# The second pair's queries projected pass by pass among the first values of a cross-attention kernel

## The chip, the cores and the metric

The kernel runs on one NeuronCore of a Trainium2 chip. The metric is device microseconds (us) of one execution, as a median over executions. Engines are called by the profile's names: PE is TensorE (PEld its weight loads), ACT is ScalarE, DVE is VectorE, POOL is GpSimd, SP is SyncE, which issues most DMAs here. All engines run their own instruction streams in order, and meet only through semaphores.

## What is computed

One layer of cross-attention in fp32: 2 batches, 512 query rows, 1024 context rows, model width 256, 16 heads of width 64, then a projection, a residual and a layer norm.

```python
qh = (q @ W_qs).reshape(B, Lq, N_HEAD, K_DIM)
kh = (k @ W_ks).reshape(B, k.shape[1], N_HEAD, K_DIM)
vh = (v @ W_vs).reshape(B, v.shape[1], N_HEAD, V_DIM)
attn = softmax(einsum('bqhd,bkhd->bhqk', qh, kh) / temperature)
out = einsum('bhqk,bkhd->bqhd', attn, vh).reshape(B, Lq, N_HEAD * V_DIM)
x = out @ fc_w + fc_b + residual
return (x - mu) * rsqrt(var + LN_EPS) * ln_g + ln_b
```

## The kernel before

Work goes in 16 phases, one for each pair of heads of each batch; phase n needs the queries and keys of pair n. To keep fp32 accuracy with the fast fp32r matmul, every operand is split into a high and a low part, and each product is three passes (`PRODUCTS`, line 26: high times high, high times low, low times high). A projection of 128 output columns over the model width of 256 is therefore three passes of two matmuls, each 128x512.

PSUM has eight banks. Four are the score tiles `st` (two tiles of two banks), one is `heads`, three are `aux` (banks 0, 1 and 2 below). Who uses which bank and in which order is a table made ahead by `uses_in_order` (line 84): it lists uses such as `("q", 1)` or `("v", 0, 2)` with their banks, and from it come `BEFORE` (who held the bank last) and `USE` (the count of `aux_done` at which a use is finished). On PE, `take(key)` (line 507) waits until the former holder of each bank has been emptied. `emptied` (line 279) says by which semaphore: the values by ACT's copy (`v_kept`), the keys of half h of pair n by DVE's low part (`qk_lo` at 3n + 2 + h).

The softmax needs a row maximum ahead of the scores. It comes from "sweeps": high-part scores of 128 queries by 512 keys, two heads, two matmuls, written to an `st` tile. DVE reduces each sweep (`pieces`, line 975). A sweep waits for the piece of the sweep two before it, since the first pair's sweeps alternate between two tiles (line 593).

The change lies in the head of the kernel, before phase 0 starts. There the program of PE is (lines 693 to 707): turn inputs, `project_q(0)`, `project_k(0, 0)`, `project_k(0, 1)`; then four times two sweeps and `project_v(0, j)` (12 matmuls of 128x256 columns, values 2j and 2j + 1); then `project_q(1)`, `max_rows(0)`, `project_k(1, 0)`; then the scores of phase 0 (`begin_scores(0)`, line 606), which wait for `negrow_done`.

DVE's program beside it is (lines 1115 to 1126, not touched by the change):

```python
            k_lo(0, 0)
            pieces(0)
            pieces(1)
            k_lo(0, 1)
            for s in range(2, FIRST):
                pieces(s)
            join_max(0)
            turn_max(0)
            widen_max(0)
            mask_max(0)
            q_lo(1)
```

Its results meet PE twice: `widen_max(0)` releases `max_rows(0)` (a transpose, line 601), and `mask_max(0)`, which reads that transpose, releases the first scores. `turn_max(0)` also releases the DMA by which SP spreads the maxima for the later scores (`spread_max`, line 328).

ACT copies each projection out of PSUM in the order of its own list: `keep_v(0, 0..3)`, `q_hi(1)`, `k_hi(1, 0)`. Bank 2 of `aux` is used by `("k", 0, 1)`, then by `("q", 1)`. Values 0 and 2 use bank 0, values 1 and 3 bank 1, the maxima bank 0, and the first key projection of pair 1 uses `heads`.

Of the kernel before, what the change touches and what calls it, by code (L numbers as in the profile page):

```python
# [11 lines left out]
B, LQ, LK, D = 2, 512, 1024, 256  # L12
HEADS, DH = 16, 64
CC = D // P
PAIRS = HEADS // 2
PHASES = B * PAIRS
QT = LQ // P
# [8 lines left out]
PRODUCTS = ((0, 0), (0, 1), (1, 0))  # L26
TURNS = CC + 2 * CC
LEFT, RIGHT, EXTRA, SINGLE, HEADS = (1, 0), (1, 2), (0, 1), (2,), (3,)
# [12 lines left out]
def prepares(n):  # L41

    return n + 2 if n + 2 < PHASES else None


def asks(n):

    return n + 3 if n + 3 < PHASES else None


def values_of(n):

    return n // 2 + 1 if n // 2 + 1 < GROUPS else None


def turned_in(n):


    return n if 2 <= n < TURNS else None
# [24 lines left out]
def uses_in_order():  # L84

    order = [(("turn", 0, g), (g % 3,)) for g in range(QT)]
    order += [(("q", 0), (1,)), (("turn", 0, 4), (2,)), (("turn", 0, 5), (0,))]
    order += [(("k", 0, 0), HEADS), (("k", 0, 1), (2,))]
    order += [(("v", 0, j), (j % 2,)) for j in range(QT)]
    order += [(("q", 1), (2,)), (("max", 0), (0,)), (("k", 1, 0), HEADS)]  # L90
    for n in range(PHASES):
        def swept(place, r, banks, n=n):
            return [(("sweep", s), banks) for s in SWEEP_PLAN[n, place, r]]

        order += swept("left", 0, LEFT) + swept("right", 0, RIGHT)
        if n == 0:
            extra = swept("extra", 0, RIGHT)
            order += [(("k", 1, 1), (0,)), extra[0], (("q", 2), HEADS), (("k", 2, 0), (0,)), extra[1],
                      (("k", 2, 1), HEADS)]
        elif prepares(n):  # L100
            order += [(("k", n + 2, 0), HEADS), (("k", n + 2, 1), (0,))]
        order += swept("left", 1, RIGHT if prepares(n) else LEFT)
        order += swept("right", 1, RIGHT) + swept("extra", 1, EXTRA)
        if n:
            order += [(("den", n - 1), SINGLE)]
        order += swept("left", 2, LEFT) + swept("right", 2, RIGHT)
        left, right = LEFT, RIGHT
        if n == 0:
            order += [(("q", 3), (0,)), (("v", 1, 0), (1,)), (("v", 1, 1), SINGLE)]
        elif n == 1:  # L110
            order += [(("q", 4), (0,)), (("turn", 1, 0), SINGLE), (("v", 1, 2), (1,)), (("turn", 1, 1), (0,)),
                      (("v", 1, 3), SINGLE)]
        elif turned_in(n) is not None:
            g, j = values_of(n), 2 * (n % 2)
            order += [(("q", n + 3), (0,)), (("turn", 1, turned_in(n)), SINGLE), (("v", g, j), (1,)),
                      (("v", g, j + 1), (0,)), (("out", n - 2, 0), SINGLE), (("out", n - 2, 1), (1,))]
            left, right = LEFT_TURN, RIGHT_TURN
        elif asks(n):
            g, j = values_of(n), 2 * (n % 2)
            order += [(("q", n + 3), (0,)), (("v", g, j), (1,)), (("out", n - 2, 0), SINGLE),  # L120
                      (("out", n - 2, 1), (0,)), (("v", g, j + 1), (1,))]
            left, right = LEFT_LATE, RIGHT_LATE
        else:
            if values_of(n):
                order += [(("v", values_of(n), 2 * (n % 2)), (0,))]
            if n == PENULT - 1:
                order += [(("max", PENULT), SINGLE)]
            if values_of(n):
                order += [(("v", values_of(n), 2 * (n % 2) + 1), (1,))]
            if n < LAST:  # L130
                order += [(("out", n - 2, 0), (0,)), (("out", n - 2, 1), SINGLE if n < PENULT else (1,))]
        if n == PENULT:
            order += [(("max", LAST), SINGLE)]
        order += swept("left", 3, left) + swept("right", 3, right) + swept("extra", 3, EXTRA)
    return order + [(("den", LAST), SINGLE)] + [(("row", t), ()) for t in range(QT)]


ORDER = uses_in_order()
PLACE = dict(ORDER)
USE = {key: i for i, key in enumerate(key for key, _ in ORDER if key[0] != "sweep")}  # L140
# [14 lines left out]
def build(nc, x, ctx_in, W_qs, W_ks, W_vs, fc_w, fc_b, ln_g, ln_b, out):  # L155
    stack = ExitStack()
    with stack:
        def sb(name, shape, dt=F32):
            return stack.enter_context(nc.sbuf_tensor(name, shape, dt))
# [4 lines left out]
        def sem(name):  # L164
            return stack.enter_context(nc.semaphore(name))

        xT = [sb(f"xT_{part}", [P, CC, B * LQ], F32R) for part in ("hi", "lo")]
# [11 lines left out]
        q = [[sb(f"q{s}_{part}", [P, LQ], F32R) for part in ("hi", "lo")] for s in range(4)]  # L179
        k = [[sb(f"k{s}_{part}", [P, LK], F32R) for part in ("hi", "lo")] for s in range(3)]  # L180
        v = [sb(f"v{s}", [P, KT, 2 * P]) for s in range(2)]
# [32 lines left out]
        def bank(key):  # L214
            at = PLACE[key]
            if at == HEADS:
                return heads
            return aux[:, at[0] * 512:(at[0] + 1) * 512]
# [24 lines left out]
        aux_done = sem("aux_done")  # L243
# [22 lines left out]
        def projected(key):  # L266

            return USE["k", key[1], 1] + 1 if key[0] == "k" and key[1] > 2 else USE[key] + 1
# [10 lines left out]
        def emptied(key, at=0):  # L279


            kind, n = key[0], key[1]
            return {
                "turn": lambda: (turned_lo, TURNS * n + key[2] + 1),
                "q": lambda: (qk_lo, 3 * n + 1),
                "k": lambda: (qk_lo, 3 * n + 2 + key[2]),
                "v": lambda: (v_kept, QT * n + key[2] + 1),
                "den": lambda: (den_kept, n + 1),
                "out": lambda: (y_done, 2 * n + key[2] + 1),
                "max": lambda: (negrow_done, ROWS[n] + 1),  # L290
                "sweep": lambda: (piece_done, 2 * n + 1 + at),
            }[kind]()
# [213 lines left out]
        def _(eng):  # L506
            def take(key):

                for other, at in BEFORE[key]:
                    eng.wait_ge(*emptied(other, at))  # L510
                return bank(key)
# [12 lines left out]
                                               ident[:, :])  # L524
                last.then_inc(aux_done, 1)

            def project(key, which, acts, at):
                to = take(key)
                n = key[1]
                for i, (a, b) in enumerate(PRODUCTS):  # L530
                    for c in range(CC):
                        last = nc.tensor.matmul(to[:, :], wqk[n % 2][a][:, which, c, :], acts[b][:, c, at:at + 512],  # L532
                                                start=(i == 0 and c == 0),
                                                stop=(i == len(PRODUCTS) - 1 and c == CC - 1))
                last.then_inc(aux_done, 1)

            def project_q(n):
                eng.wait_ge(wqk_split, n + 1)
                eng.wait_ge(turned_lo, TURNS * (n // PAIRS) + CC)
                project(("q", n), 0, xT, n // PAIRS * LQ)  # L540

            def project_k(n, half):
                eng.wait_ge(turned_lo, TURNS * (n // PAIRS) + CC + CC * (half + 1))
# [57 lines left out]
            def max_rows(n):  # L601
                to = take(("max", n))
                eng.wait_ge(wide_done, ROWS[n] + 1)
                nc.tensor.transpose(to[:, 0:P], negmax_wide[:, :], ident[:, :]).then_inc(aux_done, 1)
# [96 lines left out]
            for j in range(QT):  # L701
                sweep(2 * j)
                sweep(2 * j + 1)
                project_v(0, j)
            project_q(1)
            max_rows(0)
            project_k(1, 0)

# [91 lines left out]
        def _(eng):  # L800
# [10 lines left out]
            def q_hi(n):  # L811
                eng.wait_ge(aux_done, projected(("q", n)))
                nc.scalar.activation(q[n % 4][0][:, :], bank(("q", n))[:, :], ACT.Copy, scale=SCALE).then_inc(qk_hi, 1)

            def k_hi(n, half):
                key = ("k", n, half)
                eng.wait_ge(aux_done, projected(key))
                nc.scalar.activation(k[n % 3][0][:, half * 512:(half + 1) * 512], bank(key)[:, :], ACT.Copy) \
                    .then_inc(qk_hi, 1)

            def keep_v(g, j):
                key = ("v", g, j)
                eng.wait_ge(aux_done, USE[key] + 1)
                nc.scalar.activation(v[g % 2][:, 2 * j:2 * j + 2, :],  # L824
                                     bank(key)[:, :].rearrange("p (t n) -> p t n", t=2), ACT.Copy).then_inc(v_kept, 1)
# [52 lines left out]
            turn_hi(0, 5)  # L878
            k_hi(0, 0)
            k_hi(0, 1)  # L880
            for j in range(QT):
                keep_v(0, j)
            q_hi(1)
            k_hi(1, 0)
            for n in range(PHASES):
                c = KT * n
# [342 lines left out]
```

## Time and profile before

| | us |
|---|---|
| median of 3 runs | 434.65 |
| lowest and highest | 434.59, 435.05 |
| the profiled execution, its own time | 435.07 |
| its span in the profile, first to last instruction | 433.3 |
| PE busy in the span | 417.8 (96%) |
| POOL, ACT, DVE busy | 362.5, 312.0, 279.1 |

Times in a row are counted from the start of the span. A row of the timeline gives the start, the time to the end of the last instruction of the row, the engine, the line, what is written and read, and how many instructions it joins. Matmuls are pipelined, so the distance between starts, not the duration, tells what one occupies.

### The profile page before, as it was taken

The numbers are of one execution on the slowest core, as the hardware profiler recorded it, in microseconds if no ns is written. First come the engines' busy times: TensorE is split into PE (matmuls) and PEld (weight loads), VectorE is DVE, ScalarE is ACT, GpSimd is POOL, SyncE is SP. The second block draws the span as 40 slices with busy tenths as digits, with TensorE's granted clock in tenths as the row PEclk, the third lists the DMA queues.
The fourth block names the chain that finished last, engine by engine and source line by source line (L and its number), as shares of the span: only waits on it lengthen the run. The fifth ranks groups of instructions, "written<-read, shape, count | busy, mean of one in ns | idle before, by whom it ended". The sixth has DMA issues, their size and how long they took to land.

```text
span 433.3 us, 7323 instructions
## 1 busy us (share of the span) xinstructions
PE 417.8 (96%) x2687; PEld 266.1 (61%) x2687; DVE 279.1 (64%) x396; ACT 312.0 (72%) x386; POOL 362.5 (84%) x245
## 2 busy tenths in 40 slices
PE   5999999999999999999999999999999999999984
PEld 4675666556686665767666666766656576654423
DVE  2767565656657575665657566576665557769787
ACT  3347686877868868786887878688787868758760
POOL 4608678799989989799897999799998998989952
PEclk9999999999999999999999999999999999999998
DMA  6730203011030101202030110302012010201011
GB/s 213 210 96 16 76 3 110 1 51 38 3 109 2 64 25 50 62 2 86 2 95 18 50 39 3 109 2 65 24 52 61 5 61 2 64 0 64 1 62 48
DMA packets 19651, 22.10 MB, mean 51 GB/s; under 512 B 3488, under 2 KB 16672, under 8 KB 19616
## 3 DMA queue, kind: packets, MB, share of 16 engines
q1 hardware_dynamic: 19328, 20.58, 15.1%
q10 hardware_dynamic: 288, 1.05, 0.6%
q8 instruction: 22, 0.36, 0.3%
q14 instruction: 13, 0.11, 0.1%
HBM read 20.32 MB, written 1.31 MB: 50 GB/s over the span
## 4 chain that ended last, share of the span: by engine, by line
PE 89%; DVE 5%; issue 2%; DMA 1%; ACT 1%; POOL 0%; POOLq 0%; SPq 0%; DVEq 0%
PE heads L651 25%; PE st L636 20%; PE aux L578 10%; PE aux L597 9%; PE aux L532 7%; PE aux L562 5%; PE heads L562 4%; PE aux L689 3%; PE aux L660 3%; DVE ksum L1074 2%; DMA wqk_raw<-in_L_xattn_W_ks 1%; PE heads L532 1%; DVE y L1086 1%; PE aux L523 1%; DVE piece L990 1%
## 5 line engine op out<-in xcount | busy, mean ns | idle before, releaser
L424 POOL TENSOR_TENSOR ksum<-ksum,probs 128x1024 f32<-128x1024 f32 x84 | 200.3, 2385 | 27.9 <-ACT probs L858 21.5
L858 ACT ACTIVATE probs<-st 128x1024 f32<-128x1024 f32 x128 | 124.4, 1026 | 40.7 <-PE st L636 40.7
L651 PE MATMUL heads<-probs,v 128*64 128x512 f32 x512 | 118.7, 600 | 0.1
L868 ACT ACTIVATE st<-seed 128x1024 f32<-128x1024 f32 x118 | 118.0, 1037 | 0.0
L997 DVE TENSOR_REDUCE piece<-aux 128x1 f32<-128x512 f32 x100 | 64.4, 686 | 66.0 <-PE aux L597 65.9
L990 DVE TENSOR_REDUCE piece<-aux 128x2 f32<-128x1024 f32 x70 | 85.7, 1224 | 27.8 <-PE aux L597 27.8
L651 PEld LDWEIGHTS heads<-probs,v 128*64 128x64 f32 x512 | 33.4, 136 | 64.0 <-issue 55.5
L597 PE MATMUL aux<-k_hi,q_hi 64*128 64x512 f32 x240 | 54.1, 442 | 0.6 <-DVE y L1086 0.2
L636 PE MATMUL st<-q_hi,k_hi 64*128 64x512 f32 x256 | 51.9, 395 | 0.4 <-ACT st L868 0.4
L636 PE MATMUL st<-q_lo,k_hi 64*128 64x512 f32 x256 | 51.2, 389 | 0.0
L636 PE MATMUL st<-q_hi,k_lo 64*128 64x512 f32 x256 | 51.1, 388 | 0.0
L597 PEld LDWEIGHTS aux<-k_hi,q_hi 64*128 64x128 f32 x240 | 23.3, 183 | 36.1 <-issue 23.6
L424 POOL TENSOR_TENSOR ksum<-probs 128x1024 f32<-128x1024 f32 x14 | 33.6, 2402 | 3.4 <-ACT probs L858 3.4
L824 ACT ACTIVATE v<-aux 128x512 f32<-128x512 f32 x32 | 19.2, 600 | 19.0 <-PE aux L578 19.0
L636 PEld LDWEIGHTS st<-q_hi,k_hi 64*128 64x128 f32 x256 | 24.9, 185 | 7.2 <-ACT st L868 4.7
L636 PEld LDWEIGHTS st<-q_lo,k_hi 64*128 64x128 f32 x256 | 24.9, 184 | 4.8
L636 PEld LDWEIGHTS st<-q_hi,k_lo 64*128 64x128 f32 x256 | 24.9, 184 | 4.5
L1086 DVE TENSOR_TENSOR y<-aux,y 128x512 f32<-128x512 f32 x26 | 17.7, 688 | 15.4 <-PE aux L689 15.2
L578 PE MATMUL aux<-wv_hi,cT_hi 128*128 128x256 f32 x128 | 27.4, 295 | 0.0
L578 PE MATMUL aux<-wv_hi,cT_lo 128*128 128x256 f32 x128 | 25.7, 282 | 0.0
L578 PE MATMUL aux<-wv_lo,cT_hi 128*128 128x256 f32 x128 | 25.7, 282 | 0.0
L435 POOL TENSOR_TENSOR o_lo<-o_norm,o_hi 128x512 fp32r<-128x512 f32 x15 | 20.6, 1371 | 3.2 <-ACT o_hi L841 3.2
(136 smaller groups left out, 714.8 us busy)
## 6 DMA issues: line engine op xcount, KB each, us to landing
seed<-maxima SPq DMA_DIRECT2D x16, 512.0 KB, 3.6
wqk_raw<-in_L_xattn_W_qs SPq DMA_DIRECT2D x16, 128.0 KB, 2.7
wqk_raw<-in_L_xattn_W_ks SPq DMA_DIRECT2D x16, 128.0 KB, 2.8
wv_raw<-in_L_xattn_W_vs SPq DMA_DIRECT2D x8, 256.0 KB, 3.5
wo_raw<-in_L_xattn_fc_w SPq DMA_DIRECT2D x16, 128.0 KB, 2.1
ctx_raw<-in_ctx SPq DMA_DIRECT2D x3, 512.0 KB, 5.7
y<-in_x ACTq DMA_DIRECT2D x1, 512.0 KB, 4.0
ctx_raw<-in_ctx ACTq DMA_DIRECT2D x1, 512.0 KB, 5.2
```

The costliest lines, as they stand in the source:

```text
L424: eng.tensor_tensor(ksum[n % 2][:, :, :], left[:, :, :], probs[c % 4][:, :, :], ALU.add).then_inc(ksum_done, 1)
L532: last = nc.tensor.matmul(to[:, :], wqk[n % 2][a][:, which, c, :], acts[b][:, c, at:at + 512], start=(i == 0 and c == 0), stop=(i == len(P ...
L562: done = nc.tensor.matmul(bank(("k", n, half))[:, :], wqk[n % 2][a][rows, 1, c, :], cT[b][rows, c, at:at + 512], start=first, stop=crossed ...
L578: last = nc.tensor.matmul(to[:, t * 2 * P:(t + 1) * 2 * P], cT[ap][:, c, at:at + P], wv[wp][:, c, :], start=(i == 0 and c == 0), stop=(i = ...
L597: last = nc.tensor.matmul(sweep_bank(s, head), qh[rows, qt * P:(qt + 1) * P], kh[rows, half * 512:(half + 1) * 512], start=True, stop=True)
L636: last = nc.tensor.matmul(st_bank(c % 2, head), left[rows, keys], right[rows, :], start=False, stop=left is kh and right is ql, skip_group ...
L651: last = nc.tensor.matmul(heads[head * DH:(head + 1) * DH, :], v[n // 2 % 2][:, kt, at:at + DH], probs[c % 4][:, head, :], start=(kt == 0) ...
L858: nc.scalar.activation(probs[c % 4][:, :, :], st[c % 2][:, :].rearrange("p (h q) -> p h q", h=2), ACT.Exp).then_inc(exp_done, 1)
L868: nc.scalar.activation(st[c % 2][:, :].rearrange("p (h q) -> p h q", h=2), seed[n % 2][:, :, :], ACT.Copy).then_inc(seeded, 1)
L990: nc.vector.tensor_reduce(piece[n % 2][:, half, :, qt], both.rearrange("p (h k) -> p h k", h=2), AX.X, ALU.max, negate=True).then_inc(piec ...
L997: nc.vector.tensor_reduce(piece[n % 2][:, half, head:head + 1, qt], sweep_bank(s, head), AX.X, ALU.max, negate=True).then_inc(piece_done, 1)
L1086: nc.vector.tensor_tensor(tiles, bank(key)[:, :].rearrange("p (t d) -> p t d", d=D), tiles, ALU.add).then_inc(y_done, 1)
```

## The change

`project` and `project_q` take a list of passes (`parts`). Pass 0 takes the bank, the last pass signals `aux_done`. In the head, one pass of `project_q(1)` is put behind each of the first three values; the fourth value follows the last pass, and `max_rows(0)` follows the fourth value. The table of uses and ACT's list follow that order. DVE, POOL and SP keep their programs.

```diff
-    order += [(("v", 0, j), (j % 2,)) for j in range(QT)]
-    order += [(("q", 1), (2,)), (("max", 0), (0,)), (("k", 1, 0), HEADS)]
+    order += [(("v", 0, j), (j % 2,)) for j in range(QT - 1)]
+    order += [(("q", 1), (2,)), (("v", 0, QT - 1), (1,)), (("max", 0), (0,)), (("k", 1, 0), HEADS)]
```
```diff
-            def project(key, which, acts, at):
-                to = take(key)
+            def project(key, which, acts, at, parts=range(len(PRODUCTS))):
+                to = take(key) if 0 in parts else bank(key)
                 n = key[1]
-                for i, (a, b) in enumerate(PRODUCTS):
+                for i in parts:
+                    a, b = PRODUCTS[i]
                     for c in range(CC):
                         last = nc.tensor.matmul(to[:, :], wqk[n % 2][a][:, which, c, :], acts[b][:, c, at:at + 512],
                                                 start=(i == 0 and c == 0),
-                                                stop=(i == len(PRODUCTS) - 1 and c == CC - 1))
-                last.then_inc(aux_done, 1)
-
-            def project_q(n):
+                                                stop=(i == len(PRODUCTS) - 1 and c == CC - 1), skip_group_check=True)
+                if len(PRODUCTS) - 1 in parts:
+                    last.then_inc(aux_done, 1)
+
+            def project_q(n, parts=range(len(PRODUCTS))):
                 eng.wait_ge(wqk_split, n + 1)
                 eng.wait_ge(turned_lo, TURNS * (n // PAIRS) + CC)
-                project(("q", n), 0, xT, n // PAIRS * LQ)
+                project(("q", n), 0, xT, n // PAIRS * LQ, parts)
```
```diff
                 project_v(0, j)
-            project_q(1)
+                if j < QT - 1:
+                    project_q(1, (j,))
             max_rows(0)
             project_k(1, 0)
```
```diff
-            for j in range(QT):
+            for j in range(QT - 1):
                 keep_v(0, j)
             q_hi(1)
+            keep_v(0, QT - 1)
             k_hi(1, 0)
```

## Rows read from the trace of the kernel before

**Rows 1.** The page: busy time by engine, and the chain that ended last.

```profile
PE 417.8 (96%) x2687; PEld 266.1 (61%) x2687; DVE 279.1 (64%) x396; ACT 312.0 (72%) x386; POOL 362.5 (84%) x245
PE 89%; DVE 5%; issue 2%; DMA 1%; ACT 1%; POOL 0%; POOLq 0%; SPq 0%; DVEq 0%
```

**Rows 2.** Waits of PE, 14 to 70 us: total, times, longest.

```profile
PE st L597 <- DVE piece L990: 0.6, 2, 0.3
```

**Rows 3.** Timeline of PE, 13 to 29 us.

```profile
13.36 0.73 PE L532 MATMUL aux<-cT_hi,wqk_hi 128*128 128x512 f32 x2 [0.25 <-DVE cT_lo L961]
13.92 0.63 PE L532 MATMUL aux<-cT_lo,wqk_hi 128*128 128x512 f32 x2
14.39 0.62 PE L532 MATMUL aux<-cT_hi,wqk_lo 128*128 128x512 f32 x2
14.94 0.73 PE L597 MATMUL st<-k_hi,q_hi 64*128 64x512 f32 x4
15.61 0.51 PE L578 MATMUL aux<-wv_hi,cT_hi 128*128 128x256 f32 x2
...
17.24 0.50 PE L597 MATMUL st<-k_hi,q_hi 64*128 64x512 f32 x2
17.98 0.49 PE L597 MATMUL st<-k_hi,q_hi 64*128 64x512 f32 x2 [0.24 <-DVE piece L990]
18.40 0.51 PE L578 MATMUL aux<-wv_hi,cT_hi 128*128 128x256 f32 x2
...
20.03 0.49 PE L597 MATMUL st<-k_hi,q_hi 64*128 64x512 f32 x2
20.83 0.50 PE L597 MATMUL st<-k_hi,q_hi 64*128 64x512 f32 x2 [0.31 <-DVE piece L990]
21.26 0.50 PE L578 MATMUL aux<-wv_hi,cT_hi 128*128 128x256 f32 x2
...
22.88 0.73 PE L597 MATMUL st<-k_hi,q_hi 64*128 64x512 f32 x4
23.53 0.51 PE L578 MATMUL aux<-wv_hi,cT_hi 128*128 128x256 f32 x2
...
25.07 0.63 PE L532 MATMUL aux<-xT_hi,wqk_hi 128*128 128x512 f32 x2
...
26.50 0.30 PE L604 MATMUL aux<-ident,negmax_wide 128*128 128x128 f32 x1
...
28.18 0.50 PE L619 MATMUL st<-negrow,ones_r 64*128 64x512 f32 x2
```

**Rows 4.** Timeline of DVE, 15 to 28 us.

```profile
15.56 2.36 DVE L990 TENSOR_REDUCE piece<-st 128x2 f32<-128x1024 f32 x2 [1.07 <-PE st L597]
17.83 0.68 DVE L972 TENSOR_TENSOR k_lo<-aux,k_hi 128x512 fp32r<-128x512 f32 x1
18.43 4.61 DVE L990 TENSOR_REDUCE piece<-st 128x2 f32<-128x1024 f32 x4
23.49 2.36 DVE L990 TENSOR_REDUCE piece<-st 128x2 f32<-128x1024 f32 x2 [0.45 <-PE st L597]
...
26.22 0.13 DVE L1022 COPY negmax_wide<-negmax 128x8 f32<-128x8 f32 x1
26.84 0.69 DVE L1035 TENSOR_TENSOR negrow<-aux,mask 128x512 fp32r<-128x512 f32 x1 [0.49 <-PE aux L604]
```

**Rows 5.** Timeline of POOL: the second pair's weights split.

```profile
12.58 1.29 POOL L390 TENSOR_TENSOR wqk_lo<-wqk_raw,wqk_hi 128x512 fp32r<-128x512 f32 x1
```

**Rows 6.** Stretches: length, busy us of PE, PEld, DVE, ACT, POOL, granted clock, DMA share, GB/s.

```profile
17.00:26.00 9.00, 8.45 (x55) 6.49 (x54) 8.52 (x9) 2.39 (x4) 1.51 (x2) 1.00 0.56 189
29.00:60.00 31.00, 30.84 (x180) 18.65 (x178) 19.87 (x24) 21.53 (x26) 20.36 (x11) 1.00 0.19 61
430.00:432.00 2.00, 0.00 (x0) 0.00 (x0) 0.97 (x3) 0.00 (x0) 0.47 (x1) 0.50 0.40 132
```

**Rows 7.** Timeline of PE near the end: its longest wait inside the work.

```profile
420.73 1.08 PE L660 MATMUL aux<-ksum,ones 128*64 128x512 f32 x4 [1.67 <-DVE ksum L1074]
```

## Prediction

> **What bounds the kernel now.** I read the page first. PE is busy for 96% of the span and makes up 89% of the chain that ended last [rows 1], so what delays PE's stream delays the end, unless it falls into one of PE's few waits. Next I read the waits of PE in the stretch of the change: only two are listed, both of a sweep for a DVE piece, 0.6 us together [rows 2]. The timeline shows them as 0.24 and 0.31 us before the sweeps at 17.98 and 20.83 [rows 3]. By starts they are worth a little more. Where no sweep waits, two sweeps take 23.53 - 22.88 = 0.65 us; the second and third pair take 18.40 - 17.24 = 1.16 and 21.26 - 20.03 = 1.23 [rows 3]. So 0.51 + 0.58 = 1.09 us of PE's time is free there, which the three passes could fill.
>
> Last I read DVE beside it. From 15.56 to 23.04 (18.43 + 4.61) it has no idle time; then comes 0.45 us of waiting for the seventh sweep, then two pieces, and the small steps that end with the copy at 26.22 + 0.13 = 26.35 [rows 4]. PE starts the transpose of the maxima at 26.50 [rows 3], just as its last query pass is over. So in this stretch DVE is as much the bound as PE: 8.52 us busy in 9, against PE's 8.45 [rows 6]. The reader is to see that a sweep issued later makes DVE late, and DVE late makes the maxima late.
>
> **Filling the two waits.** Prices first. One pass of two 128x512 matmuls takes 14.39 - 13.92 = 0.47 us; the pass that starts after a wait takes 13.92 - 13.36 = 0.56; a pass followed by a sweep takes 14.94 - 14.39 = 0.55. A value followed by a query pass takes 25.07 - 23.53 = 1.54 us, followed by a sweep 22.88 - 21.26 = 1.62. DVE starts a piece 15.56 - 14.94 = 0.62 or 23.49 - 22.88 = 0.61 us after its sweep's start. A sweep starts 0.06 us after the piece that frees its tile (15.56 + 2.36 = 17.92, sweep at 17.98) [rows 3, 4]. Three passes that move are 1.4 us of PE's work, so even with both waits filled some 0.35 us more stands before the seventh sweep than now.
>
> **The wait that the change brings forward.** Pass 0 writes bank 2 of `aux`, whose last holder is the second half of the first keys. `take` waits for `emptied(("k", 0, 1))`, which is `qk_lo` at 3: DVE's third low part. In DVE's program that is `k_lo(0, 1)`, and it stands behind the first two pieces. In the trace it runs from 17.83 to 18.51 [rows 4]. Before, pass 0 came at 25.07 and the wait was long over. Now PE reaches pass 0 at 15.61 + 1.54 = 17.15 and has to stand until 18.51 + 0.06 = 18.57: a new wait of 1.42 us. The other conditions of pass 0 hold: the second pair's weights are split at 12.58 + 1.29 = 13.87 [rows 5], and the queries' inputs were used by the first pair.
>
> Queued behind that wait on PE is all the rest, the third sweep first. DVE doesn't wait at 18.43 for its piece now; it will. A rule of the Trainium skill bears on this (PSUM — Partial Sum Buffer, "Engine vs sequencer instructions"): matmuls start and complete in program order, only weight loads are pulled ahead. By it the third sweep can't pass the waiting query pass; if it could, the time would be that of the first rival below. The trace agrees as far as it can: behind the sweep that waits until 17.98 the value's matmuls, which need nothing from it, start only at 18.40 [rows 3].
>
> **The sum, by starts on PE.**
> - Pass 0 at 18.57; after a wait 0.56, and before a sweep 0.08 more (0.55 - 0.47): third sweep at 19.21 (now 17.24).
> - Two sweeps 0.65 (their piece was over at 17.92): value 1 at 19.86. Value 1.54, pass 1 0.55: fifth sweep at 21.95 (now 20.03).
> - DVE: third piece at 19.21 + 0.61 = 19.82, fourth 1.13 later (four pieces in 4.61, each 1.22 long, are 1.13 apart [rows 4]), over at 22.17. The sixth sweep would come at about 22.2, so its wait is gone or below 0.05. Value 2 at 22.60.
> - Value 1.54, pass 2 0.55: seventh sweep at 24.69, now 22.88. That is 1.81 later.
> - DVE: the seventh piece follows at 25.30, now 23.49. From there to the transpose everything is DVE's own chain, 26.50 - 23.49 = 3.01 us: transpose at 28.31.
> - PE meanwhile: value 3 starts at 24.69 + 0.65 = 25.34 and is over at 26.88. PE then has nothing to do until 28.31, a second new wait of 1.43 us. Before, the query passes covered exactly this (25.07 to 26.50 [rows 3]).
>
> As a balance: two waits of 1.42 + 1.43 = 2.85 us come, 1.09 go, together +1.76; the two ways agree within 0.05. The transpose started 0.15 us after the copy's end now, and some 0.05 of that may have been PE's own queue, which takes a little from 1.81. I take +1.75 us.
>
> **What lies behind.** After the transpose PE does `project_k(1, 0)` and then the first scores at 28.18 [rows 3]; the mask on DVE (26.84 to 27.53 [rows 4]) hides beside the key projection, and both follow the transpose at the same distance as now, so the scores start at about 29.9. ACT's copy of the queries comes earlier, but DVE's low part of them stands behind the mask in its program, so nothing is gained; ACT has idle time there for the swapped copies. `turn_max` comes 1.8 us later, and SP's store and load of the maxima with it, and so do the loads of the next weights queued behind `spread_max` on SP. Their users (the seeding of later scores on ACT, the splits on POOL) are themselves moved by the same amount, so I cost these at nothing; if one were short of slack it could add a few tenths. Could the delay be absorbed later? From 29 to 60 us PE is busy 30.84 of 31 us [rows 6]: 0.16 us is the most that an idle stretch there could give back. So the bounds of the transfer are +1.75 - 0.16 at the low end, and +1.75 plus some tenths at the high end. I take all of it.
>
> The shift is taken on the profiled execution (435.07 us, span 433.3), which lies 0.42 above the median; a shift is the same on either. 434.65 + 1.75 = 436.40 us.
>
> **The rivals.**
> - *No new wait on the bank* (the bank is free when pass 0 comes, or something else runs meanwhile). Against it is the row of `k_lo` at 17.83 [rows 4]. Then pass 0 runs at 17.15, the fourth sweep still comes at about 18.05, the fifth sweep at 20.57, and the seventh at 23.43, 0.55 later than now. DVE would give up its lead, and PE would wait for the transpose: +0.5 us, 435.15. This is the "not slower" case; it decides from the point where bank 2 is empty by 17.6. Chance 0.06.
> - *The delay is given back later*: phase 0 is short of something that is not moved, so that half or more of the 1.75 vanishes. The place would be the first 30 us of the phases; the 0.16 us of idle time speaks against it [rows 6]. +0.6, 435.25. Chance 0.07.
> - *The passes fill the waits and nothing is late*: the 1.09 us of the two waits is won and the maxima are not the bound. It needs the seventh sweep no later than now, which the sum of passes excludes unless a pass is nearly free. 434.65 - 1.09 = 433.6. Chance 0.03.
> - *The clock falls.* The granted clock is 1.00 (2.4 GHz) in both stretches and at 0.50 (1.2 GHz) only at 430 to 432, behind the last matmul [rows 6]; after a wait of 1.67 us in the work [rows 7] no slow stretch follows before the matmuls end. Two waits of 1.4 us, 10 us apart, are like that one. If the clock fell after one, the 3 us of matmuls up to the scores would take 6: 436.4 + 3 = 439.4. Chance 0.03. The Trainium skill (TensorE: Matmul & The Clock Gate, "A second HAM failure mode: psum-queue depth-cycling") tells of a kernel whose short idle times between groups made the clock go back and forth; that rule would make this rival the likely one, and the trace of before, with short waits and no fall, doesn't bear it out.
>
> **How the numbers follow.** The forecast, the new wait on bank 2 and a second one before the transpose, has 0.81: 436.40, by itself 436.1 to 436.9. The range for 8 in 10 has to allow for the two small rivals in part and for a few tenths of DMA or ACT trouble above: 435.6 to 437.2. A measurement of this kernel can tell about 0.2%, or 0.87 us, from no change, so up to 435.52 is "the same". The first two rivals (0.13) lie there; the third is faster (0.03); the forecast and the clock are slower (0.84).
>
> **What would show it.** In the timeline of PE: the first query pass at about 18.57 with a wait of some 1.4 us put down to DVE's `k_lo`; the third sweep near 19.2; no wait of a sweep for a piece; the transpose at about 28.3 after an idle time of 1.4 us; the first scores near 29.9 to 30.0; the span near 435.1. On DVE: idle time of about 1.3 us after `k_lo`, and 0.4 to 0.6 before the fifth and the seventh piece. If pass 0 starts near 17.2, the reading of the bank table is wrong; if the scores start 1.7 us later but the span doesn't, the assumption on the later phases is.

## The result

The changed kernel takes 436.56 us (median of 6 runs, 436.29 to 437.48), the kernel before 434.67 us (median of 6, 434.23 to 435.46). The ratio is 1.0044, with a 95% interval of 1.0032 to 1.0056: 1.9 us slower, between 1.4 and 2.4. The profiled execution has a span of 434.5 us, before 433.3.

One thing about reading these traces: how early the first sweep starts (14.94 us before, 14.22 after, 14.13 to 15.34 in the experiments) varies between profiled executions of programs that are alike up to there. So I count from the first sweep on. From the first sweep to the end are 433.3 - 14.94 = 418.36 us before and 434.5 - 14.22 = 420.28 us after: +1.92. The signs that the prediction names are times of the old trace, whose first sweep starts 14.94 - 14.22 = 0.72 us later; on that scale pass 0 starts at 18.65, the transpose at 28.47, the first scores at 30.15, and the span is 435.2.

The timeline of PE, kernel after, which answers to [rows 3] (its line numbers are 1 to 2 higher here: L533 projects, L599 sweeps, L580 makes values):

```profile
14.22 0.73 PE L599 MATMUL st<-k_hi,q_hi 64*128 64x512 f32 x4
14.88 0.51 PE L580 MATMUL aux<-wv_hi,cT_hi 128*128 128x256 f32 x2
...
16.18 0.40 PE L580 MATMUL aux<-wv_lo,cT_hi 128*128 128x256 f32 x2
17.93 0.70 PE L533 MATMUL aux<-xT_hi,wqk_hi 128*128 128x512 f32 x2 [1.35 <-DVE k_lo L976]
18.57 0.73 PE L599 MATMUL st<-k_hi,q_hi 64*128 64x512 f32 x4
19.23 0.50 PE L580 MATMUL aux<-wv_hi,cT_hi 128*128 128x256 f32 x2
...
20.76 0.63 PE L533 MATMUL aux<-xT_lo,wqk_hi 128*128 128x512 f32 x2
21.32 0.78 PE L599 MATMUL st<-k_hi,q_hi 64*128 64x512 f32 x4
22.03 0.50 PE L580 MATMUL aux<-wv_hi,cT_hi 128*128 128x256 f32 x2
...
23.57 0.63 PE L533 MATMUL aux<-xT_hi,wqk_lo 128*128 128x512 f32 x2
24.13 0.73 PE L599 MATMUL st<-k_hi,q_hi 64*128 64x512 f32 x4
...
26.08 0.40 PE L580 MATMUL aux<-wv_lo,cT_hi 128*128 128x256 f32 x2
27.75 0.30 PE L606 MATMUL aux<-ident,negmax_wide 128*128 128x128 f32 x1 [1.27 <-DVE negmax_wide L1026]
...
29.43 0.50 PE L621 MATMUL st<-negrow,ones_r 64*128 64x512 f32 x2
```

The first query pass waits for DVE's low part of the keys, and the third sweep stands behind it. No sweep is marked as waiting for a piece any more. At the other end the transpose of the maxima waits for DVE. The sweeps start in pairs (x4), where before two pairs were torn apart by a wait.

The timeline of DVE, kernel after, answering to [rows 4]:

```profile
17.11 0.68 DVE L976 TENSOR_TENSOR k_lo<-aux,k_hi 128x512 fp32r<-128x512 f32 x1
19.18 2.36 DVE L994 TENSOR_REDUCE piece<-st 128x2 f32<-128x1024 f32 x2 [1.40 <-PE st L599]
21.94 2.36 DVE L994 TENSOR_REDUCE piece<-st 128x2 f32<-128x1024 f32 x2 [0.39 <-PE st L599]
24.74 2.36 DVE L994 TENSOR_REDUCE piece<-st 128x2 f32<-128x1024 f32 x2 [0.45 <-PE st L599]
```

The row of four pieces without a gap that began at 18.43 before is broken into twos. Having emptied the bank, DVE is idle for 1.40 us, since the third sweep only comes behind the pass that waited for that bank; 0.39 us are idle ahead of the fifth piece.

The waits of PE from 14 to 70 us, kernel after, answering to [rows 2] (who waited for whom: total, times, longest):

```profile
PE aux L533 <- DVE k_lo L976: 1.4, 1, 1.4
PE aux L606 <- DVE negmax_wide L1026: 1.3, 1, 1.3
```

And the stretch behind the change, kernel after, in the columns of [rows 6]: PE has as little idle time as before (the third row). The first row begins within PE's first wait (16.42 to 17.93), the second just behind its second (until 27.75). The granted clock is 1.00 (2.4 GHz) in all three.

```profile
17.00:26.00 9.00, 8.07 (x52) 6.01 (x53) 6.76 (x8) 1.90 (x4) 1.39 (x2) 1.00 0.49 171
28.00:31.00 3.00, 3.00 (x21) 2.20 (x22) 1.98 (x3) 0.94 (x2) 0.00 (x0) 1.00 0.14 40
31.00:62.00 31.00, 30.85 (x180) 18.49 (x178) 19.69 (x23) 22.07 (x27) 20.86 (x12) 1.00 0.18 57
```

### The profile page after: what moved, and what is told of

It is laid out like the page before. It is cut to its first block, busy times and chain, and to the rows that moved or that the text cites. A ratio compares the mean times of both kernels' runs of the same rounds, so it can differ in the third digit from the quotient of the medians.

```text
span 434.5 us, 7325 instructions
## 1 busy us (share of the span) xinstructions
PE 417.2 (96%) x2687; PEld 265.8 (61%) x2687; DVE 279.3 (64%) x396; ACT 312.0 (72%) x386; POOL 362.4 (83%) x245
## 3 DMA queue, kind: packets, MB, share of 16 engines
q10 hardware_dynamic: 288, 1.05, 0.6%
## 4 chain that ended last, share of the span: by engine, by line
PE 89%; DVE 5%; issue 2%; ACT 1%; DMA 1%; POOL 0%; POOLq 0%; SPq 0%; DVEq 0%
PE heads L653 25%; PE st L638 20%; PE aux L580 10%; PE aux L599 9%; PE aux L533 7%; PE aux L564 5%; PE heads L564 4%; PE aux L691 3%; PE aux L662 3%; DVE ksum L1078 2%; DMA wqk_raw<-in_L_xattn_W_ks 1%; PE heads L533 1%; DVE y L1090 1%; DVE piece L994 1%; PE aux L523 1%
## 5 line engine op out<-in xcount | busy, mean ns | idle before, releaser
L599 PE MATMUL aux<-k_hi,q_hi 64*128 64x512 f32 x240 | 54.1, 442 | 0.6 <-DVE y L1090 0.2
L599 PEld LDWEIGHTS aux<-k_hi,q_hi 64*128 64x128 f32 x240 | 23.3, 183 | 36.2 <-issue 23.6
L580 PE MATMUL aux<-wv_hi,cT_hi 128*128 128x256 f32 x128 | 27.4, 295 | 0.0
L580 PE MATMUL aux<-wv_hi,cT_lo 128*128 128x256 f32 x128 | 25.7, 282 | 0.0
L580 PE MATMUL aux<-wv_lo,cT_hi 128*128 128x256 f32 x128 | 25.7, 282 | 0.0
```

Source lines behind the costliest of these rows:

```text
L580: last = nc.tensor.matmul(to[:, t * 2 * P:(t + 1) * 2 * P], cT[ap][:, c, at:at + P], wv[wp][:, c, :], start=(i == 0 and c == 0), stop=(i = ...
L599: last = nc.tensor.matmul(sweep_bank(s, head), qh[rows, qt * P:(qt + 1) * P], kh[rows, half * 512:(half + 1) * 512], start=True, stop=True)
```

## The experiments

The theory: pass 0 waits for a bank that DVE empties only behind its second piece; with it the third sweep comes late and DVE loses its lead; then the passes that stand ahead of the seventh sweep come on top; and from the seventh sweep on DVE's chain to the transpose sets the time, so that what PE saves there is not felt. The main rivals: the order itself costs (splitting a projection and changing between kinds of matmul), and only PE's own waits count, whatever DVE does.

The intervals of the timed ratios are some 0.4 to 0.5 us to either side, so effects of a few tenths are read from the starts in one profiled execution of each kernel, and the timing only says whether it contradicts them. Where passes go behind value 3 again (e4, e5, e8, e10), the table of uses and ACT's list also go back to the order of the kernel before; the diffs below leave those lines out.

The table gives each kernel's starts on PE, counted from its first sweep (us; worked out from the timelines), the rest of the span from the first scores on, and the timed ratio to the kernel before with its 95% interval.

| kernel | 7th sweep | transpose | first scores | scores to end | ratio |
|---|---|---|---|---|---|
| before | 7.94 | 11.56 | 13.24 | 405.12 | |
| after | 9.91 | 13.53 | 15.21 | 405.07 | 1.0044 (1.0032, 1.0056) |
| e1: after, other bank | 8.41 | 12.03 | 13.71 | 404.99 | 1.0008 (0.9999, 1.0017) |
| e2: before, other bank | 7.93 | 11.55 | 13.23 | 405.08 | 1.0003 (0.9994, 1.0012) |
| e3: before, wait only | 8.71 | 12.33 | 14.02 | 404.98 | 1.0018 (1.0008, 1.0027) |
| e4: one value later | 8.41 | 12.02 | 13.80 | 404.97 | 1.0003 (0.9994, 1.0011) |
| e5: last pass behind | 7.93 | 11.54 | 13.30 | 405.16 | 1.0008 (0.9997, 1.0019) |
| e6: key low first | 9.05 | 12.67 | 14.44 | 405.01 | 1.0028 (1.0019, 1.0037) |
| e7: key low late | 7.36 | 11.47 | 13.04 | 405.02 | 0.9995 (0.9986, 1.0004) |
| e8: late, one pass | 7.74 | 11.37 | 13.03 | 405.12 | 0.9999 (0.9989, 1.0008) |
| e10: half values | 7.39 | 11.62 | 13.21 | 404.92 | 1.0004 (0.9994, 1.0013) |

### The bank taken away

The changed kernel, with the queries in the bank of the heads, which was emptied before the first sweep. The first half of the second pair's keys takes bank 2 in exchange.

```diff
-    order += [(("q", 1), (2,)), (("v", 0, QT - 1), (1,)), (("max", 0), (0,)), (("k", 1, 0), HEADS)]
+    order += [(("q", 1), HEADS), (("v", 0, QT - 1), (1,)), (("max", 0), (0,)), (("k", 1, 0), (2,))]
```

> The changed kernel with one difference: the second pair's queries go to the bank of the heads, which is free since 14.5 us, and the first half of the second pair's keys to bank 2, so the first pass has no wait for DVE's low part of the keys. Theory (the wait on the bank makes the third sweep late, DVE loses its lead and is the bound up to the transpose of the maxima): some 1.2 us of the loss go, 0.5 us stay, since the last pass still stands ahead of the seventh sweep: +0.5 us against the kernel before. Rival 'the order itself' (splitting the projection and putting passes between values and sweeps costs, the wait is incidental): +1.9 us, as the changed kernel. Rival 'only PE's waits count': both piece waits are filled and nothing is late, -0.9 us.

The same swap in the kernel before:

> The kernel before with only the swap of banks of the experiment beside it (queries of the second pair in the bank of the heads, first half of its keys in bank 2). All theories: no change, within 0.1 us, since both banks are empty at 25 us; if it moves, the reading of the experiment beside it has to be corrected by as much.

Measured: 435.19 us against 434.83 for the first (+0.36; ratio 1.0008), and 434.94 against 434.83 for the second (1.0003, no change). The first pass of e1 starts without a wait, and DVE's pieces lie closer (timeline of PE, then of DVE, in e1):

```profile
16.90 0.63 PE L533 MATMUL heads<-xT_hi,wqk_hi 128*128 128x512 f32 x2
...
26.73 0.30 PE L606 MATMUL aux<-ident,negmax_wide 128*128 128x128 f32 x1 [1.26 <-DVE negmax_wide L1026]
```

```profile
17.59 0.68 DVE L976 TENSOR_TENSOR k_lo<-aux,k_hi 128x512 fp32r<-128x512 f32 x1
18.19 2.35 DVE L994 TENSOR_REDUCE piece<-st 128x2 f32<-128x1024 f32 x2
20.87 2.36 DVE L994 TENSOR_REDUCE piece<-st 128x2 f32<-128x1024 f32 x2 [0.34 <-PE st L599]
```

From the first sweep, the scores start 0.47 us later than before, against 1.97 us in the changed kernel. So with the wait on the bank 1.50 us of the loss go, and 0.47 are left. The timed interval, 0.0 to +0.7 us, does not show that the 0.47 are there, but it excludes two rivals: the order itself (+1.9), and PE's waits alone (-0.9). In e1 both piece waits are gone from the list, and the time is no better. The transpose still waits 1.26 us.

### The wait alone, with no pass moved

```diff
                 project_v(0, j)
+                if j == 0:
+                    eng.wait_ge(qk_lo, 3)
             project_q(1)
```

> The kernel before with one wait added on PE behind the first value, for DVE's low part of the first keys, and no pass moved. Theory: the third sweep comes at 18.57 instead of 17.24, but the 0.5 us that the sixth sweep waits for are partly used up, so the seventh comes 0.75 us later, and all behind it: +0.75 us. Rival 'only PE's waits count' with the full price of the wait: +1.4 us. Rival 'the order itself': at most +0.2 us.

Measured: 435.61 us against 434.83, ratio 1.0018: +0.78 us, and the same 0.78 from the first sweep to the scores (0.64 to the end of the span). The wait costs less alone (0.78) than on top of the passes (1.50), although it is nearly as long (e3, timeline of PE, then of DVE):

```profile
18.13 0.73 PE L597 MATMUL st<-k_hi,q_hi 64*128 64x512 f32 x4 [1.26 <-DVE k_lo L974]
...
20.42 0.49 PE L597 MATMUL st<-k_hi,q_hi 64*128 64x512 f32 x2
21.15 0.50 PE L597 MATMUL st<-k_hi,q_hi 64*128 64x512 f32 x2 [0.24 <-DVE piece L992]
```

```profile
18.74 4.64 DVE L992 TENSOR_REDUCE piece<-st 128x2 f32<-128x1024 f32 x4 [0.67 <-PE st L597]
```

With the third sweep late, the fourth no longer waits for a piece, so the new wait eats one of the old ones (0.5 us). In the changed kernel the passes have eaten them already. The two costs are not to be added from experiments that do one at a time: 0.78 + 0.47 = 1.25, together they cost 1.97. By the same token 1.50 us is what the wait costs in the presence of the passes, not its share of the loss in every order of counting. The rival with the wait's full price alone (+1.4) falls as well.

### One value later

The bank as in the change, but the passes behind values 1, 2 and 3, when `k_lo` is long over.

```diff
                 project_v(0, j)
-                if j < QT - 1:
-                    project_q(1, (j,))
+                if j:
+                    project_q(1, (j - 1,))
```

> The passes one value later (behind values 1, 2 and 3), bank 2 as in the changed kernel; when the first pass comes at 19.94 us the bank has been empty since 18.5. Theory: no wait on the bank; two passes ahead of the seventh sweep, of which some of the first fills the sixth sweep's wait; the seventh sweep 0.45 us later: +0.45 us. Rival 'the order itself': +1.3 to +1.9 us. Rival 'only PE's waits count': -0.3 us (one wait of 0.3 filled, nothing else).

Measured: 434.86 us against 434.83, ratio 1.0003. The timing alone would say no cost; from the first sweep the seventh comes 0.47 us later (the theory's 0.45), the scores 0.56 and the end 432.9 - 14.13 - 418.36 = 0.41. The interval of the ratio reaches to +0.5 us and down to -0.3, so it holds both 0.45 and the -0.3 of the rival, and the 0.56 of the scores lies just outside it. It excludes the order itself (+1.3 or more); for the rest it is the starts in the trace that speak for the theory, not the timing. The seventh sweep stands at 8.41 us here and in e1 alike: one gets round the bank's time by a later place, the other by another bank, and both keep what the passes ahead of it cost.

### Two passes hidden in the waits, the cover of the transpose kept

```diff
                 project_v(0, j)
-                if j < QT - 1:
+                if j < 2:
                     project_q(1, (j,))
+            project_q(1, (2,))
             max_rows(0)
```

This is with the queries in the bank of the heads.

> Queries in the bank of the heads (no wait on the bank), passes 0 and 1 behind values 0 and 1, pass 2 left behind value 3. Theory (DVE's chain from the seventh sweep to the transpose of the maxima, 3.6 us, is the bound): the two passes fill most of the waits of the fourth and sixth sweeps, the seventh sweep starts as before, so PE gets to the transpose 0.5 us earlier and waits for it: 0.0 us against the kernel before. Rival 'only PE's waits count': two passes are hidden, -0.9 us.

Measured: 435.10 us against 434.71, ratio 1.0008 (0.9997 to 1.0019); from the first sweep the seventh starts at 7.93 us and the transpose at 11.54, before 7.94 and 11.56. The timelines of PE and of DVE in e5:

```profile
19.79 0.83 PE L599 MATMUL st<-k_hi,q_hi 64*128 64x512 f32 x4
...
22.17 0.49 PE L599 MATMUL st<-k_hi,q_hi 64*128 64x512 f32 x2
22.82 0.50 PE L599 MATMUL st<-k_hi,q_hi 64*128 64x512 f32 x2 [0.15 <-DVE piece L994]
...
25.78 0.30 PE L606 MATMUL aux<-ident,negmax_wide 128*128 128x128 f32 x1 [0.38 <-DVE negmax_wide L1026]
```

```profile
20.41 4.72 DVE L994 TENSOR_REDUCE piece<-st 128x2 f32<-128x1024 f32 x4 [0.34 <-PE st L599]
```

Here the change does exactly what its placing suggests: the two passes lie in the two waits. It gains nothing. What PE saved comes back as waiting, in the rows 0.15 us before the eighth sweep and 0.38 before the transpose. By starts it is more: value 3 starts at 23.25, so the last two sweeps take 1.08 us and not 0.65, and PE is through with its pass at 24.77 + 0.47 = 25.24, 0.54 ahead of the transpose. That is 0.43 + 0.54 = 0.97 us, the two passes of 0.47 that no longer stand behind value 3. The timed +0.4 is larger than the trace's +0.1 and not clear of zero, but the -0.9 of the rival is far outside its interval.

### DVE's order around the bank

In e6 the changed kernel gets `k_lo(0, 1)` ahead of the first two pieces:

```diff
             k_lo(0, 0)
+            k_lo(0, 1)
             pieces(0)
             pieces(1)
-            k_lo(0, 1)
```

> The changed kernel with one difference: DVE makes the low part of the second half of the first keys ahead of the first two pieces, not behind them. Theory: the wait of the first pass is gone (the bank is empty at 16.4, PE comes at 17.15), but the two pieces start 0.7 us later and the fourth sweep now waits for the second of them, so the seventh sweep comes 1.05 us later than in the kernel before, and about 0.9 us earlier than in the changed one: +1.05 us against the kernel before. Rival 'the order itself': +1.9 us. Rival 'the wait on the bank is all there is': +0.5 us.

Measured: 435.76 us against 434.71, ratio 1.0028: +1.05, and the seventh sweep 9.05 - 7.94 = 1.11 us late. The timed interval, 0.8 to 1.6 us, excludes both rivals (+1.9 and +0.5). The wait goes over to the fourth sweep, which needs the second piece (timeline of PE in e6):

```profile
17.61 0.50 PE L599 MATMUL st<-k_hi,q_hi 64*128 64x512 f32 x2
18.59 0.51 PE L599 MATMUL st<-k_hi,q_hi 64*128 64x512 f32 x2 [0.48 <-DVE piece L994]
```

In e7 the kernel before gets it as late as possible, behind `widen_max(0)`, with the queries in the bank of the heads and the first half of the second pair's keys in bank 1:

```diff
             pieces(1)
-            k_lo(0, 1)
...
             widen_max(0)
+            k_lo(0, 1)
             mask_max(0)
```

> The kernel before with that low part (0.6 us of DVE) moved behind the widening of the maxima, where DVE waits for PE's transpose; the queries go to the bank of the heads and the first half of the second pair's keys to bank 1, so that nobody waits for it. Theory: DVE is freed of 0.6 us ahead of the maxima, but the waits only move: the sixth sweep's goes, the eighth sweep then waits 0.5 us for the sixth piece, so little is won: -0.1 us. Rival 'DVE's busy time is the bound': -0.6 us.

Measured: 434.64 us against 434.71, ratio 0.9995; transpose at 11.47 (before 11.56), scores at 13.04 (13.24). DVE has 0.6 us less to do ahead of the maxima and nearly nothing comes of it: now PE reaches the transpose as the later one (DVE's copy of the maxima ends at 26.04 + 0.13 = 26.17, the transpose starts at 26.81, right behind the last query pass), and the sweeps wait in other places (timeline of PE in e7):

```profile
18.37 0.50 PE L597 MATMUL st<-k_hi,q_hi 64*128 64x512 f32 x2 [0.24 <-DVE piece L990]
...
23.44 0.51 PE L597 MATMUL st<-k_hi,q_hi 64*128 64x512 f32 x2 [0.24 <-DVE piece L990]
...
26.81 0.27 PE L604 MATMUL aux<-ident,negmax_wide 128*128 128x128 f32 x1
```

The timed interval, -0.6 to +0.2 us, holds the theory's -0.1 and just reaches the rival's -0.6; it is the trace that speaks against the rival.

### Versions meant to be better than both

e8 is e7 with pass 0 between the third and the fourth sweep, and the other two behind value 3 (the diff is against the changed kernel, and leaves out the changes that e7 has too).

```diff
                 sweep(2 * j)
+                if j == 1:
+                    project_q(1, (0,))
                 sweep(2 * j + 1)
                 project_v(0, j)
-            project_q(1)
+            project_q(1, (1, 2))
```

> As the experiment beside it, and pass 0 of the second pair's queries between the third and the fourth sweep, where PE waits for a piece; passes 1 and 2 stay behind value 3. Theory: the pass fills the wait of the fourth sweep and delays nothing; the seventh sweep comes 0.45 us earlier than in the kernel before and PE is through at the same time as DVE: -0.4 us. Rival 'the order itself': +0.2 us or more.

Measured: 434.62 us against 434.71, ratio 0.9999; the interval, -0.5 to +0.3 us, holds the forecast and the rival alike. The scores start 0.21 us earlier from the first sweep on, half of the forecast: the pass between the two sweeps takes 1.09 us from sweep to sweep (16.54, 16.97, 17.63), against the 0.74 us that the two sweeps are apart with the wait [rows 3] (timeline of PE in e8).

```profile
16.54 0.50 PE L599 MATMUL st<-k_hi,q_hi 64*128 64x512 f32 x2
16.97 0.73 PE L533 MATMUL heads<-xT_hi,wqk_hi 128*128 128x512 f32 x2
17.63 0.50 PE L599 MATMUL st<-k_hi,q_hi 64*128 64x512 f32 x2
```

e10 goes further: half values of six matmuls between single sweeps, so that no sweep waits.

```diff
+            sweep(0)
+            sweep(1)
+            project_v(0, 0, (0,))
+            project_q(1, (0,))
+            sweep(2)
+            project_v(0, 0, (1,))
+            sweep(3)
+            project_v(0, 1, (0,))
...
+            sweep(7)
+            project_v(0, 3)
+            project_q(1, (1, 2))
```

> Low part of the keys late as in the two runs before, queries in the bank of the heads, and the first pass of the queries and half values (6 matmuls) spread one by one between single sweeps, so that no sweep waits for a piece; passes 1 and 2 behind value 3. Theory (starts counted from the first sweep, prices of the kernel before): seventh sweep at 6.9 us (before 7.94), DVE ready for the transpose at 10.5, PE there at 11.04, so PE's own work is the bound again: transpose 0.5 us earlier than before (11.56), scores too, -0.5 us in time. Rival 'the single sweeps' changes of shape cost what the waits cost': 0.0 us.

Measured: 434.78 us against 434.71, ratio 1.0004: no change. This one went against me and to its rival; the interval, -0.3 to +0.6 us, excludes the forecast of -0.5. DVE is fed with hardly a gap (one row of eight pieces, busy for 9.51 of its 9.93 us) and done with its part ahead of PE (its copy of the maxima ends at 25.33), yet PE comes to the transpose at 25.89 - 14.27 = 11.62, not at 11.04 (timelines of PE and of DVE in e10):

```profile
19.00 0.49 PE L600 MATMUL st<-k_hi,q_hi 64*128 64x512 f32 x2
19.42 0.51 PE L580 MATMUL aux<-wv_hi,cT_hi 128*128 128x256 f32 x2
19.76 0.40 PE L580 MATMUL aux<-wv_hi,cT_lo 128*128 128x256 f32 x2
20.00 0.40 PE L580 MATMUL aux<-wv_lo,cT_hi 128*128 128x256 f32 x2
20.33 0.49 PE L600 MATMUL st<-k_hi,q_hi 64*128 64x512 f32 x2
```

```profile
14.89 9.93 DVE L1005 TENSOR_REDUCE piece<-st 128x2 f32<-128x1024 f32 x8 [1.07 <-PE st L600]
```

A single sweep and half a value take 20.33 - 19.00 = 1.33 us, of which the six value matmuls are 6 x 0.12 = 0.72 (two start 0.24 apart). That leaves 0.61 us for one sweep standing alone. A pair with a whole value takes 23.53 - 21.26 = 2.27 us [rows 3], less 12 x 0.12 = 1.44: 0.83 for two sweeps. So tearing a pair apart costs 2 x 0.61 - 0.83 = 0.39 us, and with three pairs torn 1.2 us, about the 1.09 us of waits that it was to fill. With half a value at 0.72 + 0.09 and the step from the sweep to it at 0.42, as [rows 3] have them, the same stretch would take 1.23 us. The missing 0.10 is the value's first two matmuls, which take 0.34 us after a sweep (19.42 to 19.76) and not 0.24. With six half values behind sweeps that makes 0.6 us, the distance between 11.04 and 11.62.

## Why the prediction was right

The forecast was 436.40 us; measured are 436.56. The mechanism and its places are those that the trace shows. Taking the new wait away (e1, e4), adding it alone (e3), moving DVE's low part (e6, e7) and filling the old waits with the cover of the transpose kept (e5) moved the starts as the mechanism has it. The attempts to gain by it did less well: e8 got half of its forecast and e10 missed, for a price of shape changes that is no part of this prediction. By its steps, starts counted from the first sweep:

- **Pass 0 waits for `k_lo(0, 1)`.** Forecast: PE there at 17.15, standing until 18.57, 1.42 us. Measured: PE free at 16.18 + 0.24 = 16.42, pass at 17.93, 1.51 us. DVE ends that low part at 17.11 + 0.68 = 17.79; the pass follows after 0.14 us, where I had taken the 0.06 us of a sweep behind a piece. The third sweep is at 4.35 us, forecast 4.27.
- **Passes ahead of the sweeps.** 0.64, 0.56 and 0.56 us each up to the sweep, forecast 0.64, 0.55 and 0.55. The fifth sweep is at 7.10, forecast 7.01; it carries on the 0.08 above.
- **The sixth sweep's wait.** Taken as gone or below 0.05, and not counted: from the fifth sweep to value 2 are 22.03 - 21.32 = 0.71 us, not 0.65. With it the seventh sweep is at 9.91, forecast 9.75, before 7.94: 1.97 late, not 1.81.
- **DVE's chain from there.** 3.01 us from the seventh piece to the transpose; measured 27.75 - 24.74 = 3.01. From the seventh sweep to the transpose it is 3.61 to 3.63 us in all kernels of the table but e7 and e10, where PE is the later one. The 0.05 that I took off for PE's queue was not there.
- **PE's second wait.** 1.43 us forecast; PE free at 26.08 + 0.24 = 26.32, transpose at 27.75: 1.43.
- **All of it arrives at the end.** From the first scores on, every kernel of the table takes 404.9 to 405.2 us; a delay of 1.97 us there is given back by less than 0.1. What I had costed at nothing (the store and load of the maxima, the loads queued behind them on SP, the splits on POOL) moved with the rest: counted from the first sweep, the store of the maxima is issued 1.97 us later (11.39 and 13.36) and the next weights' split on POOL starts 2.03 later (18.37 and 20.40). So the rival of a delay given back later is out.

The sum was thus 0.2 us short in the trace (1.97 against 1.75), by 0.08 of the signal to the pass, 0.06 of the sixth sweep, 0.06 of the discount and rounding. The timed 1.9 us can't tell the two apart; that it lies within 0.2 us of the forecast is closer than its interval (1.4 to 2.4) can vouch for.

Of the rivals, "no new wait on the bank" was made true by e1, at +0.36 timed and +0.47 in the trace, forecast +0.5. "Filled waits and nothing is late" was given its best chance in e5 and gave nothing. The clock stayed at 1.00 behind both new waits (the rows from 17 to 26 and from 28 to 31 us), as it had after the wait of [rows 7]; that rival is out for waits of 1.5 us in this stretch, nothing more.

## What to carry to other kernels

Before work is moved forward into an engine's waits, look at what its output buffer needs: a condition that was met long ago at the old place may be the latest of all at the new one, and in an in-order engine everything behind it pays. Then follow the partner engine: a wait between two engines that hand work back and forth is not free time if filling it makes the next hand-over late, and at the end of such a stretch the moved work may have been the cover for the partner's last steps. Price a filler with the changes of shape that it brings: here tearing a pair of short matmuls apart cost about as much as the wait that it filled.

## What was not expected of the hardware

- A sweep (two matmuls on 64 rows each, 512 columns) that stands alone between matmuls on all 128 rows costs PE 0.61 us, two in a row 0.83 us (e10 against [rows 3]). 0.10 us of each is the slower start of the value behind it. A query pass between two sweeps makes them start 1.09 us apart (e8).
- From the end of a DVE instruction to the start of the PE matmul that waits for it are 0.06 us for a sweep [rows 3, 4], but 0.14 us for the query pass in the changed kernel (17.79 to 17.93). The record narrows it down. In e3 a sweep waits for that same DVE instruction and starts 0.06 us behind it (17.39 + 0.68 = 18.07, sweep at 18.13), so it is not `k_lo`. In the kernel before the key pass at 13.36 starts 0.06 us behind the `cT_lo` that ends at 13.30, so it is not a pass on 128 rows as such either. The cause stays open. The transposes behind `widen_max(0)` start 0.14 to 0.15 us after it in the changed kernel, e1, e4, e5 and e6.
